# Keys made token-major by transposing DMAs, and a new order of VectorE's tails and output copies

## The diff under test

`kf` is laid out by unit of 128 tokens, so that one unit's keys are one contiguous stretch per partition. For units from 4 on, SyncE issues a transposing DMA from `kf` to one of four `ktm` tiles two steps ahead; TensorE's transposes and VectorE's copy stay for units 0 to 3 only. In VectorE's order the tails of the step before come ahead of `normalise_out`, and `evict_oT` ahead of the tails of the second fill; both concern only steps that have tails, the last ones.

```diff
+            def key_transpose(u):
+                if u % 4 == 0:
+                    e.wait_ge(S["ac_fill"], idx[("k", u // 4, 7)] + 1)
+                e.wait_ge(S["pe_D"], updates_before(u - 3))
+                e.dma_start(out=ktm[u % 4][:], in_=kf[u // 4 % 2][:, u % 4].rearrange("p f t -> p (f t)"),
+                            transpose=True).then_inc(S["d_kT%d" % (u % 4)], 16)
+
             decay(0)
             for u in range(NU):
+                if KD <= u + 2 < NU and has_update(u + 2):
+                    key_transpose(u + 2)
...
-                if has_update(u):
+                if u < KD:
                     if u >= 2:
                         e.wait_ge(S["dv_res"], 2 * (u - 1))
                     for i in range(8):
-                        k = tr(psb[4][:, i * 128:(i + 1) * 128], k_[:, i, t0:t0 + 128], i == 0, i == 7)
+                        k = tr(psb[4][:, i * 128:(i + 1) * 128], k_[:, u % 4, i, :], i == 0, i == 7)
                     k.then_inc(S["pe_kT"], 1)
...
                 if has_update(u):
-                    e.wait_ge(S["dv_kt"], updates_before(u) + 1)
+                    if u < KD:
+                        e.wait_ge(S["dv_kt"], u + 1)
+                    else:
+                        e.wait_ge(S["d_kT%d" % (u % 4)], 16 * kt_uses[u])
+                        e.wait_ge(S["dv_res"], 2 * (u - 1))
...
-                if upd:
-                    v.wait_ge(S["pe_kT"], nup + 1)
-                    v.tensor_copy(ktm[:], psb[4][:]).then_inc(S["dv_kt"], 1)
+                if u < KD:
+                    v.wait_ge(S["pe_kT"], u + 1)
+                    v.tensor_copy(ktm[u % 4][:].rearrange("p f t -> p (f t)"), psb[4][:]).then_inc(S["dv_kt"], 1)
+                for it in tails[4]:
+                    w1_tail(*it[1:])
                 if u >= 4:
                     normalise_out(u - 1)
-                for it in tails[4] + tails[0]:
+                for it in tails[0]:
                     w1_tail(*it[1:])
...
+                if u >= 1:
+                    evict_oT(u - 1)
                 for it in tails[2]:
                     w1_tail(*it[1:])
-                if u >= 1:
-                    evict_oT(u - 1)
                 v.reduce_sum(col4(4), e1[:], axis=AX.X).then_inc(S["dv_Z"], 1)
...
-                        s.wait_ge(S["pe_kT"], updates_before(4 * (c - 1)))
-                    act((kf if kind == "k" else qf)[c % 2][:, f, :], src[:], AF.Silu).then_inc(S["ac_fill"], 1)
+                        s.wait_ge(S["pe_D"], updates_before(4 * (c - 1)))
+                    if kind == "k":
+                        act(kf[c % 2][:, :, f, :], src[:].rearrange("p (a t) -> p a t", a=4), AF.Silu
+                            ).then_inc(S["ac_fill"], 1)
```

More of the change, by code:

```diff
@@ L77, in build_program @@
     qf = [at("qf%d" % i, 84 + 16 * i, [128, 8, 512], BF16) for i in range(2)]
-    kf = [at("kf%d" % i, 92 + 16 * i, [128, 8, 512], BF16) for i in range(2)]
+    kf = [at("kf%d" % i, 92 + 16 * i, [128, 4, 8, 128], BF16) for i in range(2)]
     x1t = at("x1t", 132, [128, 8, 512], BF16)
@@ L82, in build_program @@
     vt = [at("vt%d" % i, 144 + 2 * i, [128, D], BF16) for i in range(2)]
-    ktm = at("ktm", 148, [128, D], BF16)
+    ktm = [at("ktm%d" % i, kb, [128, 8, 128], BF16) for i, kb in enumerate((148, 199, 201, 203))]
     lg = at("lg", 150, [128, 256], F32)
@@ L188, in build_program @@
     eb_uses = {u: sum(1 for w in range(u + 1) if w % 2 == u % 2 and has_update(w)) for u in range(NU)}
+    KD = 4
+    kt_uses = {u: sum(1 for w in range(KD, u + 1) if w % 4 == u % 4 and has_update(w)) for u in range(NU)}
     w1_order = {it[1:]: i for i, it in enumerate(it for it in plan if it[0] == "w1")}
@@ L525, in _ @@
                     for kc in range(2):
-                        k = mm(ps[2][:, h * 128:(h + 1) * 128], k_[:, 2 * h + kc, t0:t0 + 128],
+                        k = mm(ps[2][:, h * 128:(h + 1) * 128], k_[:, u % 4, 2 * h + kc, :],
                                q[:, 2 * h + kc, t0:t0 + 128], start=kc == 0, stop=kc == 1)
                 k.then_inc(S["pe_S"], 1)
-                if has_update(u):
+                if u < KD:
                     if u >= 2:
@@ L555, in _ @@
                             mm(ps[4][:, (2 * h + kc) * 64:(2 * h + kc + 1) * 64],
-                               ktm[:, (2 * h + kc) * 128:(2 * h + kc + 1) * 128],
+                               ktm[u % 4][:, 2 * h + kc, :],
                                pp[u % 2][:, h * 64:(h + 1) * 64], start=True, stop=True)
@@ L877, in evict @@
                         s.wait_ge(S["pe_L"], 4 * (c - 1))
-                        s.wait_ge(S["pe_kT"], updates_before(4 * (c - 1)))
-                    act((kf if kind == "k" else qf)[c % 2][:, f, :], src[:], AF.Silu).then_inc(S["ac_fill"], 1)
+                        s.wait_ge(S["pe_D"], updates_before(4 * (c - 1)))
+                    if kind == "k":
+                        act(kf[c % 2][:, :, f, :], src[:].rearrange("p (a t) -> p a t", a=4), AF.Silu
+                            ).then_inc(S["ac_fill"], 1)
+                    else:
+                        act(qf[c % 2][:, f, :], src[:], AF.Silu).then_inc(S["ac_fill"], 1)
                 elif kind == "z":
```

## The computation

```python
# attention: gated slot attention, H=4 heads, K=V=256, M=64 slots
q = swish(x @ Wq); k = swish(x @ Wk); v = x @ Wv
f = log_sigmoid(x @ Wf) / 8;  s = 1 - exp(f)
# per token t:
hk = hk * exp(f_t) + k_t (outer) s_t          # [K, M] per head
p  = softmax(q_t * K**-0.5 @ hk)
hv = hv * exp(f_t) + s_t (outer) v_t          # [M, V] per head
o_t = p @ hv
x1 = layernorm(x + (rmsnorm(o) * g) @ Wo)
# feed-forward
h = x1 @ W1 + b1
a = relu(h + quantum_phase * w_imag * sin(theta + 0.1 * h) * 0.1)
y = layernorm(x1 + a @ W2 + b2)
```

## Baseline

| | |
|---|---|
| median of 3 runs | 1539.92 us (1539.53 to 1801.55) |
| profiled execution | 1538.89 us, span 1537.4 us |
| spans of the eight cores | 1532.2 to 1537.4 us |
| TensorE busy | 1484.7 us (97%) |
| VectorE busy | 706.0 us (46%) |
| ScalarE busy | 566.8 us (37%) |
| GpSimd busy | 519.4 us (34%) |
| share of TensorE in the chain that ended last | 92% |

### One profiled run, no edit

The page is one execution under the profiler, slowest core; times in us unless marked ns, Lnnn a source line. Parts: engine busy times, 40 slices in busy tenths (PEclk is TensorE's granted clock), DMA queues, the critical chain, the costliest instruction groups (busy, mean ns, idle before and its releaser), DMA issues.

```text
span 1537.4 us, 25570 instructions; the slowest of 8 cores (1532.2 to 1537.4 us)
## 1 busy us (share of the span) xinstructions
PE 1484.7 (97%) x8288; PEld 725.2 (47%) x8448; DVE 706.0 (46%) x1383; ACT 566.8 (37%) x1095; POOL 519.4 (34%) x817
## 2 busy tenths in 40 slices
PE   5999999999999999999999999999999999999997
PEld 2455555555555555444444444444444444444443
DVE  0155454545444446653462462552543643642632
ACT  1465555555555555541230230330320320421410
POOL 2056666666666666633201101102102002002002
PEclk9999999999999999999999999999999999999999
DMA  9925446544545456778104004012021021031001
GB/s 139 162 68 108 104 118 131 117 114 104 120 102 124 101 124 121 155 181 265 42 1 124 14 3 121 14 36 101 1 69 69 1 83 55 1 93 72 15 28 55
DMA packets 78093, 132.82 MB, mean 86 GB/s; under 512 B 45422, under 2 KB 49548, under 8 KB 76044
## 3 DMA queue, kind: packets, MB, share of 16 engines
q1 hardware_dynamic: 65292, 88.72, 20.5%
q0 software_dynamic: 12672, 42.47, 15.3%
HBM read 114.89 MB, written 50.36 MB: 107 GB/s over the span
## 4 chain that ended last, share of the span: by engine, by line
PE 92%; DVE 3%; issue 2%; ACT 1%; DMA 1%; POOL 0%; DVEq 0%; POOLq 0%; ACTq 0%
PE ps L483 28%; PE ps L660 26%; PE ps L458 14%; PE ps L503 7%; PE ps L474 6%; PE ps L441 2%; PE ps L644 2%; PE ps L466 2%; DMA wk_s<-wk 1%; PE ps L606 1%; PE ps L652 1%; PE ps L488 1%; PE ps L526 1%; DVE otm L717 1%; PE ps L598 1%
## 5 line engine op out<-in xcount | busy, mean ns | idle before, releaser
L483 PE MATMUL ps<-x1t,w 128*128 128x512 bf16 x2004 | 443.0, 379 | 5.0 <-DVE uu L702 2.3
L483 PEld LDWEIGHTS ps<-x1t,w 128*128 128x128 bf16 x2048 | 199.6, 98 | 241.8 <-issue 3.4
L893 ACT ACTIVATE sn<-ps,fwork 128x512 bf16<-128x512 f32 x256 | 175.6, 686 | 258.3 <-PE ps L483 244.2
L702 DVE SCALAR_TENSOR_TENSOR uu<-sn,fwork,ps 128x512 bf16<-128x512 bf16 x256 | 190.9, 746 | 122.2 <-ACT sn L893 122.0
L421 POOL TENSOR_TENSOR small<-small 128x1 f32<-128x1 f32 x31 | 6.0, 193 | 645.9 <-DVE yp L821 645.9
L660 PE MATMUL ps<-w,ach 128*128 128x512 bf16 x911 | 204.1, 379 | 0.9
L660 PE MATMUL ps<-w,acl 128*128 128x512 bf16 x907 | 203.6, 379 | 1.1
L997 ACT ACTIVATE junky<-yp 128x1024 bf16<-128x1024 f32 x31 | 32.8, 1057 | 406.3 <-DVE yp L821 393.4
L821 DVE SCALAR_TENSOR_TENSOR yp<-ps,xr 128x512 f32<-128x512 f32 x64 | 41.7, 689 | 257.5 <-PE ps L660 218.7
L660 PEld LDWEIGHTS ps<-w,acl 128*128 128x128 bf16 x928 | 90.8, 98 | 109.4
L660 PEld LDWEIGHTS ps<-w,ach 128*128 128x128 bf16 x928 | 90.7, 98 | 109.6
(11 more groups left out here) (130 smaller groups left out, 1622.0 us busy)
## 6 DMA issues: line engine op xcount, KB each, us to landing
xres<-x SPq DMA_DIRECT2D x32, 512.0 KB, 5.6
x1f_scr<-x1f SPq DMA_DIRECT2D x32, 512.0 KB, 3.5
xr<-x1f_scr SPq DMA_DIRECT2D x32, 512.0 KB, 3.3
y<-yp SPq DMA_DIRECT2D x31, 512.0 KB, 2.8
xc<-xt POOLq DMA_DIRECT2D x8, 1024.0 KB, 11.2
x1b_scr<-x1f POOLq DMA_DIRECT2D x32, 256.0 KB, 6.7
w2b_scr<-w POOLq DMA_DIRECT2D x16, 512.0 KB, 8.5
w<-w POOLq DMA_DIRECT2D x16, 512.0 KB, 11.4
```

The source lines that it names most:

```text
L483: k = mm(out[:], w1[f // 8][:, f % 8, dc, :], x1t[:, dc, :], start=dc == 0, stop=dc == 7)
L702: v.scalar_tensor_tensor(uu[m % 2][:], sn[m % 2][:], CC[:, f:f + 1], ps[bank[n]][:], ALU.mult, ALU.add).then_inc(S["dv_u"], 1)
L893: act(sn[m % 2][:], src[:], AF.Sin, scale=0.1, bias=BS[:, f:f + 1]).then_inc(S["ac_fill"], 1)
```

## On the chip

Change in run time: -0.65%.

| | before | changed |
|---|---|---|
| median | 1540.38 us (4 runs) | 1529.36 us (4 runs, 1527.64 to 1531.71) |
| profiled execution's span | 1537.4 us | 1526.0 us |
| TensorE busy in it | 1484.7 us | 1482.5 us |
| VectorE busy in it | 706.0 us | 691.4 us |

The ratio is 0.9935 with a 95% interval of 0.9922 to 0.9947: 10 us faster by the ratio, 11 us by the medians. Executions in which a whole die ran at a lower clock, or which took over 1.5% more than the fastest of the same kernel, are left out of every ratio.

The account below looks back on a forecast made before the run. The prediction took TensorE, busy for 97% of the span, to bound the kernel. From 1539.9 us it took 11.7 us for key transposes and 2.5 us for the reordering, giving 1525.7 us, predicted as 1526 us, range 1520 to 1535 us.

Parts of the forecast that it names:

- The sum of 14.2 us: Whole predicted gain: 11.7 us from removed key transposes on TensorE plus 2.5 us from VectorE's changed order.
- The gain per unit: TensorE, 26 updating units from 4 on: each removed group of key transposes saves 0.45 us, 11.7 us in all.
- The reordering: VectorE's changed order, acting only in the last steps: 2.5 us of TensorE's waits counted as won back.
- 7.1 us of waits: TensorE's waits in the last steps: 2.9 us for output copy ofm; 2.3, 1.6 and 0.3 us for the tails' uu.
- No new wait: SyncE's queue: one added transposing DMA per unit, ahead of the decay transfers, was expected to make nothing wait.
- the issue time: SyncE: a key transpose, a quarter of a measured 1 MB one, should take 1.4 to 2.6 us.
- the 4 us until the decay store: SyncE, middle step: the key transpose begins near 404.6 us, the decay store is due at 408.8 us.
- The strongest way to the other side: Transposes hold SyncE 10 us or more; decay rows reach GpSimd 1 to 2 us late every step; end near 1565 us.

## Looking back

### Why the prediction was right in the time and wrong in its parts

The time forecast, 1526 us with a range of 1520 to 1535 us, held: 1529.36 us were measured, 11 us under the 1540.38 us of before. That it came so near is in part luck. The sum of 14.2 us was near by two errors that nearly cancel, one term too large and one too small, and a loss that was ruled out is what lies between.

- **The cause of the measured gain.** With the keys' DMAs left out the kernel ran in 1523.68 us against 1539.2 us, 15.5 us less. From the first score group to the end an undisturbed core wins 15.2 us: 9.0 us from TensorE's 26 groups of key transposes (1462.4 us with VectorE's new order alone, 1453.4 us with the transposes gone too) and 6.2 us from VectorE's new order in the last steps (1468.6 us before, 1462.4 us with the order alone). About 5 us of the whole are then lost on the slowest core, because the decay row comes late.
- **The gain per unit was right, the count was not.** The prediction took 26 x 0.45 us = 11.7 us. The spacing of the score groups fell by 0.45 us only for the units 5 to 13 and 17 to 27, 20 of the 26. In unit 4 it did not move: a product there waited 1.0 us for ScalarE before and 1.4 us after, so the removed work was slack. In unit 16 it did not move either, and in unit 14 it fell by 0.2 us. In units 28 to 30 the keys account for 0.1 us or less each; there TensorE waits 1.0 to 1.2 us at a time for VectorE's tails.
- **The reordering was sized too small.** It was put at 2.5 us, a part of 7.1 us of waits, since some of them lie behind the last step and no order was to change those. Alone it made the kernel 7 us faster (1539.2 to 1532.13 us), and 5.2 of the 6.2 us that a core gained in the mean lie behind the last score group. The waits shrank by 3 to 4 us, and with them went a fall of the granted clock. Before, it was 0.70 and 0.96 in two stretches of 5 us on core 1, that is 3.4 us at 1.2 GHz, in which about 1.7 us of work at full speed are missed; with the new order it stayed at 1.00. Seven of the eight cores had such a fall. The eighth had none and gained 4.8 us, so the clock is worth 1.4 us of the 6.2 us in the mean. About 1 us is not accounted for. The Trainium skill, page "TensorE: Matmul & The Clock Gate", Part 1, says that the gate follows how busy the engine has been. The trace agrees as far as that the clock fell only after waits of TensorE, in the last steps two of about 2 us in quick succession; on the eighth core the same waits brought no fall.
- **"No new wait" was wrong.** The prediction compared the issue time (1.4 to 2.6 us forecast, 1.46 us measured) with the 4 us until the decay store. What counted was how late the small transfers behind it came through. The transposes land in 8.5 us, and over the steps SyncE's wait for the store grew from at most 7.0 us to 13.7 us on core 5; in most steps the slack hides it. In step 11 of three of the eight cores it did not. Two long issues stood ahead of the store (12.85 us for the 1 MB transpose of x1t, 10.75 us before, and 5.01 us for the keys). It left 8.1 us later against the step than before, the row was then issued behind GpSimd's weight transfer and landed in 9.1 us in place of 2.8 us. GpSimd waited 9.2 us for it, TensorE 4.5 us, its granted clock fell to 0.66 for 5 us, and the core lost 6.6 us. The strongest way to the other side, a transpose that holds SyncE long and makes the decay rows late in every step, had the right mechanism in part. But the issue was short in all but a few steps, and TensorE had to wait for the row once on a core and not 26 times.
- **What makes it late, and what is shown of it.** With the transposes issued behind the decay transfers the kernel took 1524.9 us (2 of 32 spans of cores over 1523 us, against 17 of 32); with plain copies of the same bytes in the old place, 1523.36 us (none). So it takes both: a transposing transfer, and its place ahead of a small transfer on which the next step depends. Moving the 1 MB transpose of x1t away from them did not help (ratio 0.9934 against 0.9935): waits turned up in other steps. All ten waits of TensorE for the key state that lasted over 1 us in the profiles had a row issued behind a weight transfer of GpSimd. That this transfer is what slows the row's landing was not tested; rows landed as slowly in other steps, where TensorE did not wait.
- **Why the parts do not add up.** VectorE's new order alone gave a ratio of 0.9955, the keys' transposing DMAs alone, with the old order, 0.9994 (0.9984 to 1.0004), both together 0.9935. On undisturbed cores they do add up: 6.2 us and 8.7 us alone, 15.2 us together. But with the DMAs alone the slowest core had two late rows in the profiled execution and lost all of its gain. Why it was hit harder than with the full change stays open.

Open as well is why some cores are hit and others not: they run the same program, and the timing between their transfers varies from execution to execution.

### What to carry to other kernels

A transfer moved into an in-order queue is to be priced by what stands behind it: ask how late the small dependent transfers after it may be, and put it behind them; here that took 5 us of loss down to about 1 us. Ask too which transfers of other queues a late one will then meet. On several cores the slowest counts, so one late row on some of the cores costs as much as on all, and the median core's trace does not show it. A long wait on TensorE can cost more than its length: each of the waits of 2.6 us or more for the key state or an input chunk was followed by a stretch at the lower clock, and the wait of 4.5 us cost 6.6 us. So taking away the longest wait of a kernel can be worth more than its row says.

### What the runs showed of the hardware that was not expected

- A transposing DMA of 256 KB from SBUF to SBUF needed 1056 packets, 1.46 us of issue and 8.5 us to land in the median of core 5 (4.5 to 5.7 us where it stood behind the decay transfers); a plain copy of the same bytes 144 packets, 0.47 us and 3.4 us. The quickest of either form landed alike, in 3.1 and 2.7 us, so in these traces the form costs time to land only beside other traffic, and to issue always. The Trainium skill, "Advanced Engine Details and Errata", section "X-Bar Transpose (TRN2)", says that transpose DMAs are as fast as regular ones; the medians and the issue times differ, and they decide here.
- Issue time is not constant: behind the 1 MB transpose one key transpose held SyncE for 5.01 us where the median was 1.46 us, and the issue of the 1 MB transpose took 12.85 us in step 8 against 6.0 us in the feed-forward part. Once, in the kernel with this transpose moved to step 13, it took 30.8 us.
- A 1 KB store waited up to 13.7 us behind such transfers of its queue: the key transpose and the load issued ahead of it landed just before it. The Trainium skill, "DMA: Bandwidth & Descriptors", section "Queues, rings and completion order", says that each DMA engine takes a ring's descriptors in order; the waits agree, since with the transposes behind the store its longest wait was 9.7 us. The slow landing of the decay row in step 11 is not of this kind, as the transpose and the load ahead of it had landed by 254.6 us, when it was issued.
- Kernels without a disturbance repeat to 0.2 us on all eight cores from the first score group on (1453.3 to 1453.5 us); the spread of their spans, 3 us, comes from the arrival of the first weights.
